# Sliding-window attention: scores kept for 64 of 128 key positions per query, in smaller tiles of TensorE, and a turn of one stage more

**Trace summary.** One profiled execution on the slowest core, in us unless ns is written; L12 is line 12 of the kernel. 1 busy time (PEld: TensorE's weight loads), 2 busy tenths in 40 slices (PEclk: granted clock), 3 DMA queues, 4 the chain that ended last, 5 costly groups with the idle time before them and its releaser, 6 DMA issues.

```text
span 3733.8 us, 107155 instructions
## 1 busy us (share of the span) xinstructions
PE 3538.1 (95%) x32150; PEld 2903.0 (78%) x32150; DVE 3225.2 (86%) x11410; ACT 3120.4 (84%) x10429; POOL 2498.5 (67%) x2608
## 2 busy tenths in 40 slices
PE   7998999988999988999988999998999998999997
PEld 6776888866888876888876888876888875888885
DVE  5777999978999978999978999978999988999986
ACT  3446999976999976999986999985999985999993
POOL 1004888864888864888864888864888874888870
PEclk9999999999999999999999999999999998999998
DMA  1000000000000000000000000000000000000001
GB/s 54 15 14 1 1 0 0 0 24 7 1 0 0 0 24 7 1 0 0 0 24 7 1 0 0 0 12 19 1 0 0 0 0 30 2 0 0 0 0 46
DMA packets 29681, 27.29 MB, mean 7 GB/s; under 512 B 5454, under 2 KB 26956, under 8 KB 28748
## 3 DMA queue, kind: packets, MB, share of 16 engines
q1 hardware_dynamic: 29516, 25.30, 2.2%
HBM read 23.19 MB, written 2.10 MB: 7 GB/s over the span
## 4 chain that ended last, share of the span: by engine, by line
PE 80%; ACT 4%; DVE 4%; issue 3%; POOL 1%; DMA 0%; DVEq 0%; ACTq 0%; POOLq 0%; SPq 0%
PE bank L365 61%; PE bank L521 9%; PE bank L564 9%; ACT prob L811 2%; DVE resid L1190 1%; DVE hid_raw L1167 1%; ACT gate L878 1%; POOL region L1300 1%; DVE xr L1180 1%; DVE region L1073 0%; DVE xn L1185 0%; ACT region L794 0%; ACT hid L887 0%; ACT v L806 0%; DMA region<-in_x 0%
## 5 line engine op out<-in xcount | busy, mean ns | idle before, releaser
L811 ACT ACTIVATE prob<-prob,nmax 128x128 f32<-128x128 f32 x3072 | 1194.8, 396 | 2.9 <-DVE nmax L1096 2.9
L1294 POOL TENSOR_TENSOR region<-region 128x512 f32<-128x512 f32 x768 | 986.3, 1285 | 312.0 <-DVE region L1073 215.9
L365 PE MATMUL bank<-wqkv,xs 128*128 128x512 f32 x3456 | 1103.5, 429 | 35.7 <-issue 15.8
L1073 DVE TENSOR_TENSOR region<-bank,tab 128x1024 f32<-128x1024 f32 x768 | 917.2, 1213 | 28.0 <-ACT region L794 18.5
L1304 POOL TENSOR_TENSOR prob<-prob,rl 128x512 f32<-128x512 f32 x768 | 800.2, 1042 | 159.1 <-DVE rl L1102 157.7
L1096 DVE CUSTOM_DVE_ANT_0 prob<-bank,maskf,rnorm 128x128 f32<-128x128 f32 x3072 | 880.0, 347 | 14.1 <-issue 14.1
L365 PEld LDWEIGHTS bank<-wqkv,xs 128*128 128x128 f32 x3456 | 572.7, 192 | 177.8 <-issue 78.6
L1300 POOL TENSOR_TENSOR region<-region,rnorm 128x512 f32<-128x512 f32 x384 | 401.1, 1045 | 298.7 <-ACT rnorm L800 298.7
L811 ACT ACTIVATION_READ_ACCUMULATOR prob<-prob,nmax 128x1 f32 x3072 | 593.5, 193 | 0.0
L794 ACT ACTIVATE region<-bank 128x512 f32<-128x512 f32 x768 | 455.9, 594 | 80.3 <-PE bank L365 55.1
L1079 DVE TENSOR_REDUCE ss<-region 128x8 f32<-128x512 f32 x768 | 520.8, 679 | 0.0
(11 more groups left out here) (112 smaller groups left out, 4678.9 us busy)
## 6 DMA issues: line engine op xcount, KB each, us to landing
region<-in_Wqkv SPq DMA_DIRECT2D x6, 1536.0 KB, 6.4
wo<-in_Wo SPq DMA_DIRECT2D x6, 512.0 KB, 7.0
xin<-in_x SPq DMA_DIRECT2D x32, 64.0 KB, 1.8
xin<-in_fside SPq DMA_DIRECT2D x32, 64.0 KB, 1.9
out<-region SPq DMA_DIRECT2D x8, 256.0 KB, 2.3
w_raw<-in_W SPq DMA_DIRECT2D x6, 341.0 KB
w_raw<-in_W SPq DMA_DIRECT2D x6, 128.0 KB
w_raw<-in_W SPq DMA_DIRECT2D x6, 42.5 KB
```

The source lines that it names most:

```text
L365: return nc.tensor.matmul(out, lhsT, rhs, start=start, stop=stop, skip_group_check=not group)
L811: last = nc.scalar.activation(prob[:, g, k, :], prob[:, g, k, :], ACT.Exp, bias=nmax[:, g, k:k + 1], scale=-1.0, accum_out=lsum[:, g, k:k ...
L1073: nc.vector.tensor_tensor(uv[:, c, :, :].rearrange("p a (h d) -> p a h d", h=8), x, tb, ALU.mult).then_inc(rot_done[c], 1)
L1294: nc.gpsimd.tensor_tensor(u, u, w[:, :, ::-1, :], ALU.add).then_inc(add_done[c], 1)
```

**Old kernel.**

| | before |
|---|---|
| time, median of 3 runs (lowest to highest) | 3732.73 us (3732.47 to 3734.91) |
| the profiled execution: its time, its span | 3736.04 us, 3733.8 us |
| busy share of the span: PE, PEld, DVE, ACT, POOL | 95%, 78%, 86%, 84%, 67% |
| mean granted TensorE clock | 0.981 of full speed |
| the chain that ended last, by engine | PE 80%, ACT 4%, DVE 4%, issue 3%, POOL 1% |

**Reference program.**

```python
# 16 heads of 64, windows of 32 queries; x is (32, 128, 128) float32; six layers
def local_attention(q, k, v):            # per head: n = 128, w = 32, nw = 4
    bk2, bv2 = look(bk), look(bv)        # each window sees the window before it and itself: 64 keys
    mask = (it < jb) | (it > jb + w) | (jb == -1)
    sim = jnp.einsum('bhwie,bhwje->bhwij', bq, bk2) * QK_SCALE      # QK_SCALE = 8
    sim = jnp.where(mask, -jnp.finfo(sim.dtype).max, sim)
    attn = jax.nn.softmax(sim, -1)
    return jnp.einsum('bhwij,bhwje->bhwie', attn, bv2)

def attn_layer(x, Wqkv, qs, ksc, Wo):
    q, k, v = split(x @ Wqkv)            # 128 -> 3 * 1024
    q, k = l2norm(q) * qs, l2norm(k) * ksc
    q, k = rotary(q), rotary(k)
    return local_attention(q, k, v) @ Wo

for i in range(6):
    x = attn_layer(shift_tokens(x), ...) + x
    x = ffn_layer(shift_tokens(x), ...) + x          # layer norm, 128 -> 2 * 341, gelu gate, 341 -> 128
```

**Change tried.** Scores take 64 slots per query in place of 128 columns. Queries 0 to 63 have keys 0 to 63, queries 64 to 95 have keys 32 to 95, queries 96 to 127 have keys 64 to 127. Two heads share a row of 128 columns, so all 16 heads lie in two PSUM banks. The mask is written there by two bfloat16 products with an identity, and 64 products of 64 x 32 weights with 64 columns add onto it. One reduction per bank gives the maxima; the exponential reads PSUM and takes the inverse norm as its scale. Eight blocks are transposed in place of sixteen. V is multiplied in 48 products of 64 x 64 weights with 64 or 32 columns, into two banks; V rows that lie on other partitions than their slots are moved by four DMAs per sequence from SBUF to SBUF. The rows of Wo are loaded in another order to fit. A turn now works on five sequences (six per layer's opening, four in its closing in place of three), and all engines' orders are rewritten: one of two V copies and one of two transposed-probability copies go from ScalarE to VectorE, and GpSimd writes the norm's product after its second and third additions. The orders of ACT, DVE and POOL are left out here.

```diff
...
@@ -45,6 +45,11 @@
     GB = 4
     NG = B // GB
     HG = 4
+    SL = 64
+    WIN = ((0, 64, 0), (64, 32, 32), (96, 32, 64))
+    PARTS = ((0, 0), (32, 0), (64, 32), (96, 64))
     assert D == 128 and N == 128 and H == 16 and DH == 64 and len(FCH) == 3
...
-        held = sb("held", [1, 4])
-        nmax = sb("nmax", [128, 4, HG])
-        prob = sb("prob", [128, 4, HG, 128])
-        probT = sb("probT", [128, 4, HG, 128])
-        lsum = sb("lsum", [128, 4, HG])
-        rl = sb("rl", [128, 4, HG])
+        v = sb("v", [128, 2, 2, 8, DH])
+        vw = sb("vw", [128, 2, 2, 8, DH])
+        nmax = sb("nmax", [128, 2, 8])
+        nbias = sb("nbias", [128, 2, 8])
+        prob = sb("prob", [128, 2, 8, SL])
+        probT = sb("probT", [128, 8, 128])
+        lsum = sb("lsum", [128, 2, 8])
+        rl = sb("rl", [128, 2, 8])
         oT = sb("oT", [128, 8, 128])
...
+            def shift_values(l):
+                with sp.Fori(0, B // 2) as j:
+                    for side in range(2):
+                        it = sp.snap(l * B + j * 2 + side)
+                        sp.wait_ge(v_done[0], it + 1)
+                        sp.wait_ge(v_done[1], it + 1)
+                        sp.dma_start(vw[0:64, side, 1, :, :], v[64:128, side, 0, :, :]).then_inc(vw_done[side], 16)
+                        sp.dma_start(vw[0:64, side, 0, :, :], v[32:96, side, 0, :, :]).then_inc(vw_done[side], 16)
+                        sp.dma_start(vw[64:128, side, 0, :, :], v[32:96, side, 1, :, :]).then_inc(vw_done[side], 16)
+                        sp.dma_start(vw[64:128, side, 1, :, :], v[0:64, side, 1, :, :]).then_inc(vw_done[side], 16)
+            with sp.Fori(0, L - 1) as l:
+                shift_values(l)
+                sp.wait_ge(wo_done, l * B + B)
+                load_attn(l + 1)
+                sp.wait_ge(ffn_done, l * NG * 2 + NG * 2)
+                load_ffn(l + 1)
+            shift_values(L - 1)
...
-            def scores(q, i):
-                pe.wait_ge(qT_done[i], q.it + 1)
-                pe.wait_ge(kT_done[i], q.it + 1)
+            def scores(q):
+                for i in range(2):
+                    pe.wait_ge(qT_done[i], q.it + 1)
+                    pe.wait_ge(kT_done[i], q.it + 1)
+                    if later(q):
+                        pe.wait_ge(exp_done[i], q.it)
                 for side in range(2):
-                    if i:
-                        pe.wait_ge(max_done[side], q.it + 1)
-                    elif later(q):
-                        pe.wait_ge(max_done[2 + side], q.it)
+                    mm(SC[side][:, :], ident_b[:, :], mask[:, :].unsqueeze(1).to_broadcast([128, 8, SL]), group=False)
+                for p in range(8):
+                    for a, b in PARTS:
+                        for side in range(2):
+                            r = slice(64 * side, 64 * side + 64)
+                            last = mm(SC[side][a:a + 32, p * SL:(p + 1) * SL], qT[r, p, a:a + 32], kT[r, p, b:b + SL], start=False, group=False)
+                last.then_inc(score_done, 1)
+            def transpose_prob(q, i):
+                pe.wait_ge(prob_done[i], q.it + 1)
+                if i:
+                    pe.wait_ge(probT_done[0], q.it + 1)
+                elif later(q):
+                    pe.wait_ge(oT_done[1], q.it)
                 for k in range(HG):
-                    for side in range(2):
-                        r = slice(64 * side, 64 * side + 64)
-                        last = mm(SC[side][:, k * 128:(k + 1) * 128], qT[r, 4 * i + k, :], kT[r, 4 * i + k, :])
-                        if k == HG - 1:
-                            last.then_inc(score_done, 1)
-            def transpose_prob(q, g):
-                pe.wait_ge(prob_done[g], q.it + 1)
-                if g:
-                    pe.wait_ge(probT_done[g - 1], q.it + 1)
-                elif later(q):
-                    pe.wait_ge(probT_done[3], q.it)
-                for k in range(HG):
-                    last = nc.tensor.transpose(PT[:, k * 128:(k + 1) * 128], prob[:, g, k, :], ident[:, :])
-                last.then_inc(probT_psum[g], 1)
-            def times_v(q, i):
-                pe.wait_ge(probT_done[2 * i], q.it + 1)
-                pe.wait_ge(probT_done[2 * i + 1], q.it + 1)
-                pe.wait_ge(v_done[i], q.it + 1)
-                if i:
-                    pe.wait_ge(oT_done[0], q.it + 1)
-                elif later(q):
+                    last = nc.tensor.transpose(PT[:, k * 128:(k + 1) * 128], prob[:, i, 2 * k:2 * k + 2, :].rearrange("p a b -> p (a b)"), ident[:, :])
+                last.then_inc(probT_psum[i], 1)
+            def values(par, t, n, w):
+                r = slice(64 * t, 64 * t + 64)
+                if w == 2 * t:
+                    return v[r, par, t, n, :]
+                return vw[r, par, (w + 1) % 2 if t == 0 else 1 - w, n, :]
+            def times_v(q):
+                for i in range(2):
+                    pe.wait_ge(probT_done[i], q.it + 1)
+                    pe.wait_ge(v_done[i], q.it + 1)
+                pe.wait_ge(vw_done[q.par], q.half * 64 + 64)
+                if later(q):
                     pe.wait_ge(lv_done, q.it)
-                for k in range(HG):
-                    for side in range(2):
-                        last = mm(OB[64 * side:64 * side + 64, k * 128:(k + 1) * 128], v[:, q.par, 8 * i + 2 * k + side, :],
-                                  probT[:, 2 * i + side, k, :])
-                last.then_inc(av_done[i], 1)
+                mm(OB[:, 0:SL], ident_b[:, :], mask[:, :])
+                for k in range(4):
+                    for w, (a, n, _) in enumerate(WIN):
+                        for t in range(2):
+                            for side in range(2):
+                                last = mm((OB, PT)[t][64 * side:64 * side + 64, k * 128 + a:k * 128 + a + n], values(q.par, t, 2 * k + side, w),
+                                          probT[64 * t:64 * t + 64, 4 * side + k, a:a + n])
+                last.then_inc(av_done, 1)
             def out_project(q):
                 pe.wait_ge(oT_done[0], q.it + 1)
...
             def iteration(q, first_up=None):
+                if q[1]:
+                    project(q[1], 2)
+                if q[2]:
+                    transpose_k(q[2], 0)
+                if q[4]:
+                    out_project(q[4])
+                if q[1]:
+                    project(q[1], 1)
+                if q[2]:
+                    transpose_k(q[2], 1)
+                if q[1]:
+                    project(q[1], 3)
                 if q[3]:
-                    times_v(q[3], 1)
+                    transpose_prob(q[3], 0)
+                if q[4]:
+                    norm_mean(q[4])
+                if q[2]:
+                    scores(q[2])
+                if q[4]:
+                    norm_var(q[4])
+                if q[1]:
+                    transpose_q(q[1], 0)
+                if q[3]:
+                    transpose_prob(q[3], 1)
+                if q[1]:
+                    project(q[1], 5)
+                    transpose_q(q[1], 1)
+                if q[3]:
+                    times_v(q[3])
                 if first_up is not None:
                     pe.wait_ge(split_ffn, first_up * 2 + 1)
                     ffn_up(first_up * NG, 0, True)
...
             def copy_v(q, i):
                 act.wait_ge(proj_done[4 + i], q.it + 1)
                 if later(q, 2):
-                    act.wait_ge(av_done[i], q.it - 1)
-                nc.scalar.copy(v[:, q.par, 8 * i:8 * i + 8, :], PJ[i][:, :].rearrange("p (a b) -> p a b", a=8)).then_inc(v_done[i], 1)
-            def exps(q, g):
-                act.wait_ge(max_done[g], q.it + 1)
-                for k in range(HG):
-                    last = nc.scalar.activation(prob[:, g, k, :], prob[:, g, k, :], ACT.Exp, bias=nmax[:, g, k:k + 1], scale=-1.0,
-                                                accum_out=lsum[:, g, k:k + 1])
-                last.then_inc(exp_done[g], 1)
-            def copy_probT(q, g):
-                act.wait_ge(probT_psum[g], q.it + 1)
-                if later(q):
-                    act.wait_ge(av_done[g // 2], q.it)
-                nc.scalar.copy(probT[:, g, :, :].rearrange("p a b -> p (a b)"), PT[:, :]).then_inc(probT_done[g], 1)
+                    act.wait_ge(av_done, q.it - 1)
+                nc.scalar.copy(v[:, q.par, :, 4 * i:4 * i + 4, :].rearrange("p t (k s) d -> p t k (s d)", k=2),
+                     PJ[i][:, :].rearrange("p (k t e) -> p t k e", k=2, t=2)).then_inc(v_done[i], 1)
+            def exps(q, i):
+                act.wait_ge(bias_done[i], q.it + 1)
+                if later(q):
+                    act.wait_ge(probT_psum[i], q.it)
+                for p in range(8):
+                    last = nc.scalar.activation(prob[:, i, p, :], SC[i][:, p * SL:(p + 1) * SL], ACT.Exp, bias=nbias[:, i, p:p + 1],
```

(205 more changed lines are left out.)

147 lines of the change are left out of this document (33 added, 114 removed).

**After the run.** Faster: a run takes 1.0% less time than it did.

The changed kernel takes 3695.0 us (median of 4 runs, 3690.86 to 3699.88) beside 3733.82 us for the kernel before in the same session. The ratio is 0.9896, with a 95% interval of 0.9879 to 0.9913: faster by 1.04%, where 4.6% was forecast.

The account below looks back on a forecast made before the run. The prediction took TensorE to bound attention: 192 turns shorter by 1.0 us take 192 us off 3,733 us, and six longer closings give back about 20, for 3,560 us. Range 3,330 to 3,850 us.

Parts of the forecast that it names:

- TensorE sets the pace before: In a layer's attention before the change: TensorE's matmuls busy without a gap, turns of 14.8 us, 192 of them 2,842 us.
- TensorE loses about 1.0 us a turn: TensorE's turn: half the probability transposes go, about 1.0 us; score and V products with masks stay at 4.5 us.
- The rival forecast, 30 ns for a small product and a slower kernel of 4,080 us: TensorE's small products at 30 ns add 1.7 us net a turn; chance of slower by over 0.2%: 0.27.
- The other engines lose more, so their slack lets TensorE run on: Attention turn: VectorE minus 1.9 us, ScalarE gives up 2.3 us of copies, GpSimd halves its normalising; five stages use the slack.
- ScalarE's exponentials get shorter: ScalarE's turn: 16 exponentials are shortened, besides 2.3 us of copies given up; no size given for the shortening.
- A turn loses 1.0 us: Every attention turn becomes 1.0 us shorter, 192 us over 192 turns.
- The longer closings give back about 20 us: At the layers' ends: six longer closings cost about 20 us of the gain.

**Why the gain was a quarter of the forecast.**

The main cause: a small VectorE product that the change adds is held by GpSimd, and it stands ahead of the copy that the output projection waits for. It costs 100 to 108 us of the 3,695, by three comparisons. The change brings the scale of the softmax's shift as a separate product, `nbias` = `nmax` x `rnorm`, on 8 elements per partition with both inputs in SBUF. It takes 0.16 us when it starts ahead of a GpSimd operation, and up to 1.27 us when it starts behind one; it then ends 0.02 to 0.03 us after GpSimd does, in each of the 322 cases, of 384, in which it took over 0.2 us. With only the copy put ahead of this product the kernel took 3587 us, against 3695 us. With the product replaced by an operation with one SBUF input it took 3591 us, and the operation never took over 0.163 us. With these same values written from two SBUF inputs it took 3690 us. The Trainium skill, "SBUF — State Buffer", in its section "SBUF: two separate sides", says that a VectorE operation with two SBUF inputs and a GpSimd operation that reads SBUF take a shared port pair as an exclusive lock, and that the loser blocks for the whole of the other's instruction; these runs agree with it, with 0.16 us against up to 1.27 us. The kernel before had no such operation in its turn: VectorE's products there all took one input from PSUM. Products of that form aren't held in the changed kernel either (`region<-bank,tab`, 1.16 to 1.23 us in all 768 cases).

The trace of the kernel before shows the hold already, between the turns, while GpSimd prepares the next layer's weights and VectorE works on the feed-forward part (minimum, median and maximum ns):

```profile
L1185 DVE TENSOR_TENSOR xn<-xr,xn x48: 676/682/1778, 807.0 to 3693.2; 128x512 fp32r<-128x512 f32 x48
L1180 DVE TENSOR_SCALAR xr<-xb,par x48: 539/546/1257, 796.8 to 3688.5; 128x512 f32<-128x512 f32 x24, 128x512 f32 x24
```

`xn<-xr,xn` has both inputs in SBUF. Ten times it began inside a GpSimd operation, and all ten took 1.76 to 1.78 us in place of 0.68. So the price was to be read there before the change. The second line warns of more: this scaling reads one block and a column per partition, and behind GpSimd it took up to 1.26 us in place of 0.55. Which property of it brings that wasn't tried.

The forecast of 3,560 us, step by step:

- **TensorE sets the pace before: right.** It was busy for all of a stretch of 100 us and held 80% of the chain that ended last, and the turn was 15.0 us (the forecast read 14.8 from counts).
- **TensorE loses about 1.0 us a turn: mis-sized, with the right sign.** The forecast took 18 ns for a small product. A score product of 64 x 32 weights with 64 columns costs 11.6 ns, and the V product 1.6 us for 96, 17 ns each. The two mask products went the other way: 0.60 us a turn, where the forecast put 0.45 (its own rows, 68 to 73 ns for 128 columns, make 0.55 to 0.58), and a third, ahead of the V product, takes 0.19 us and was left out. TensorE's busy time was 15.0 us in a turn of 15.0; with the copy put first it is 96 us of 100, 13.4 us in a turn of 13.95. So it lost about 1.6 us, not 1.0.
- **The rival forecast, 30 ns for a small product and a slower kernel of 4,080 us: refuted.** On quarter tiles with 128 columns it had been 34 ns; with 64 columns on an eighth of the array it is a third of that.
- **The other engines lose more, so their slack lets TensorE run on: this is the step that failed.** It summed VectorE's durations (16 maxima replaced by two reductions and two copies, 1.9 us less a turn) and left out the two bias products. As a sum of work that was near: with the one-input bias operation VectorE is busy 12.2 us a turn, 1.6 less than before. But slack on VectorE doesn't help TensorE when the one copy that TensorE waits for stands behind a product that GpSimd holds for 1.0 us, and in the changed kernel that wait closes most turns at 14.6 us. VectorE's busy share, about 90%, gave no sign of it, since a held operation counts as busy.
- **ScalarE's exponentials get shorter: wrong.** Half the columns brought nothing. The mean went from 396 ns for 128 columns out of SBUF to 421 ns for 64 columns out of PSUM with a scale per partition, and with the read of the sum behind it one follows the next every 0.38 to 0.39 us in both kernels. So ScalarE was near the path too. With the bias operation replaced by the one-input one and one V copy of 0.58 us put back on ScalarE, the turn went from 13.95 to 14.4 us and the kernel took 3689 us.
- **A turn loses 1.0 us: right only without the hold, and then by luck.** Free of it, turns are 13.95 us: TensorE's work fell by 1.6 us, and 0.5 us of waiting came in that the forecast didn't have. In the changed kernel most turns are 14.6 us.
- **The longer closings give back about 20 us: too little by half.** It is 42 us. Between layers there is one more turn with few stages left in it. From the last inverse norms of the second layer to the first gate activation of its feed-forward part it was 31.4 us before and is 40.9 us after, while the granted TensorE clock of that stretch was 1.00 before and 0.82 after.

The last point is seen in the windows of these stretches. Before, then after:

```profile
1355.60:1387.00 31.40, 23.06 (x199) 18.09 (x197) 13.10 (x59) 18.37 (x65) 13.14 (x15) 1.00 0.11 37
```

```profile
1329.00:1370.00 41.00, 26.10 (x429) 21.18 (x428) 15.48 (x33) 18.56 (x71) 12.71 (x14) 0.82 0.13 43
```

TensorE works 3 us more in a stretch that is 9.6 us longer, so most of it is waiting between stages. The granted clock stood at half, 1.2 of 2.4 GHz, from 1348 to 1361 us; it fell while TensorE stood mostly idle, busy for 1.6 of the 5 us from 1345 to 1350. How much of the 9.6 us the clock took wasn't tried, nor whether the added stage alone brings the rest. The stretch from there to the next layer's first inverse norms gives about 2 us back.

The sum with the measured terms, for the kernel with the copy ahead of the product: the 186 turn intervals inside the layers are 192.6 us shorter in all, the boundaries and the last layer's end 46.9 us longer and the start 1.7 us shorter, together -147.4 us, the difference of the spans (3733.8 to 3586.4). The product ahead of the copy gives back 3695 - 3587 = 108 us, and 39 us are left of the 173 that were forecast.

**What to carry to other kernels.**

Before adding a VectorE operation to a turn in which GpSimd works, look at where its inputs lie and not only at its size: here two inputs in SBUF made a product of 0.16 us last until the GpSimd operation beside it had ended. A product with one input from PSUM and a reduction of one SBUF input weren't held, and a place behind the copy that the busiest engine waits for took the cost off the path; a scaling with one SBUF block was held, so one SBUF input alone is no safe rule. Look in the trace before for VectorE operations whose maximum is far over their median. In this turn, with several engines at 85 to 95%, work taken off the leading one was worth only what the others' fixed orders let through, so follow the copy or product that the leader will wait for next. With one more stage in the software pipeline each layer's end took 5 to 8 us longer here, so count that in.

**What the hardware showed that was not expected.**

- The hold brings about two rhythms in one kernel, 13.95 and 14.6 us a turn, of which only the long one lasted; they are told apart by less than 0.2 us in when the two operations start. In the short one `nbias` starts 0.004 to 0.023 us ahead of GpSimd's addition and takes 0.16 us; in the long one it starts 0.04 us or more behind it. What tips a layer from the one into the other wasn't tried.
- Small products on an eighth of the array went at 11.6 ns each (64 columns, with a weight load each), where before a small one had not been seen under 34 ns (128 columns on a quarter).
- An exponential with its sum costs 0.38 to 0.39 us per 128-partition block whether it has 128 columns from SBUF or 64 from PSUM with a scale per partition.
